# A decoder layer on one core: products with v placed by step of the group and by half of the queries

**Profile.** How to read it: one execution, slowest core, us unless ns; L and a number is a source line. 1 busy time by engine, 2 the same in 40 slices (tenths; PEclk the granted TensorE clock), 3 DMA queues, 4 the chain that set the end, 5 groups by cost and what they waited for, 6 DMA issues and landing times.

```text
span 117.7 us, 2649 instructions
## 1 busy us (share of the span) xinstructions
PE 109.5 (93%) x960; PEld 82.9 (70%) x960; DVE 91.5 (78%) x194; ACT 73.4 (62%) x161; POOL 51.2 (44%) x105
## 2 busy tenths in 40 slices
PE   5988899999999999999999999999999999999920
PEld 5945555765565455555555778999999999999910
DVE  6499999788879898898755177776986899956672
ACT  0967587697989898998867645346564435546200
POOL 7852173549997765959111000222542206322211
PEclk9999999999999999999999999999999999999995
DMA  1847799000000000000000000000000000100001
GB/s 34 246 165 251 194 408 398 9 0 0 0 6 6 0 0 6 0 0 6 0 0 0 0 6 0 0 0 0 0 6 0 3 3 6 45 0 0 6 0 45
DMA packets 2877, 5.43 MB, mean 46 GB/s; under 512 B 432, under 2 KB 2224, under 8 KB 2480
## 3 DMA queue, kind: packets, MB, share of 16 engines
q1 hardware_dynamic: 2000, 4.40, 10.8%
q10 hardware_dynamic: 864, 0.85, 2.2%
HBM read 4.99 MB, written 0.26 MB: 45 GB/s over the span
## 4 chain that ended last, share of the span: by engine, by line
PE 79%; DVE 6%; issue 5%; DMA 4%; ACT 2%; POOLq 1%; POOL 1%; DVEq 0%
PE ring L1167 21%; PE o_bank L1091 15%; PE e_bank L1184 11%; PE ring L1029 9%; PE e_bank L1063 8%; DMA x_sb<-x_rows_dram 4%; PE e_bank L946 2%; PE e_bank L1072 2%; PE e_bank L951 2%; DVE junk L680 1%; PE e_bank L947 1%; PE e_bank L1075 1%; PE e_bank L1128 1%; PE e_bank L1111 1%; PE e_bank L1149 1%
## 5 line engine op out<-in xcount | busy, mean ns | idle before, releaser
L879 DVE TENSOR_REDUCE neg_max<-ring 128x2 f32<-128x1024 f32 x32 | 38.0, 1221 | 4.3 <-PE ring L1029 4.1
L516 ACT ACTIVATE probs<-e_bank 128x512 f32<-128x512 f32 x64 | 34.3, 597 | 7.6 <-PE e_bank L1063 7.1
L409 POOL TENSOR_TENSOR x<-x,scaled 128x256 f32<-128x256 f32 x14 | 10.4, 743 | 30.3 <-ACT scaled L560 17.9
L1091 PE MATMUL o_bank<-probs,v_aug 128*32 128x256 f32 x256 | 20.2, 391 | 0.0
L1063 PE MATMUL e_bank<-q_max,k_band 32*128 32x256 f32 x128 | 19.0, 326 | 0.1
L1184 PE MATMUL e_bank<-wd_sb,ctx_sb 128*128 128x128 f32 x140 | 18.3, 274 | 0.0
L1184 PEld LDWEIGHTS e_bank<-wd_sb,ctx_sb 128*128 128x128 f32 x140 | 17.0, 191 | 0.0
L821 DVE SCALAR_TENSOR_TENSOR silu<-tanh_sb,ring 128x512 f32<-128x512 f32 x18 | 12.3, 685 | 4.7 <-ACT tanh_sb L544 4.4
L1029 PE MATMUL ring<-k_band,q_band 32*128 32x512 f32 x64 | 15.5, 493 | 0.3 <-ACT k_band L451 0.2
L829 DVE TENSOR_TENSOR ctx_sb<-ring,silu 128x512 f32<-128x512 f32 x18 | 12.4, 691 | 3.6 <-PE e_bank L1184 3.2
L560 ACT ACTIVATE scaled<-e_bank,weight 128x128 f32<-128x128 f32 x24 | 7.5, 366 | 11.8 <-PE e_bank L1184 11.8
(11 more groups left out here) (166 smaller groups left out, 198.2 us busy)
## 6 DMA issues: line engine op xcount, KB each, us to landing
wg_sb<-w_gate_dram SPq DMA_DIRECT2D x1, 1152.0 KB, 5.0
wu_sb<-w_up_dram SPq DMA_DIRECT2D x1, 1152.0 KB, 8.3
wd_sb<-w_down_dram SPq DMA_DIRECT2D x1, 1152.0 KB, 10.6
ctx_sb<-ctx_t_dram ACTq DMA_DIRECT2D x2, 256.0 KB, 5.5
flip_sb<-x_flip_dram SPq DMA_DIRECT2D x2, 128.0 KB, 5.2
x_sb<-x_rows_dram ACTq DMA_DIRECT2D x1, 128.0 KB, 4.6
x_sb<-x_rows_dram SPq DMA_DIRECT2D x1, 128.0 KB, 5.2
out_dram<-x SPq DMA_DIRECT2D x1, 128.0 KB, 1.8
```

The lines of the kernel that those rows point to most:

```text
L409: nc.gpsimd.tensor_tensor(x2_b, x2_b, scaled[:, m % 2, :], ALU.add).then_inc(added, 1)
L516: nc.scalar.activation(probs[:, w % 3, 2 * jp + half, :, :], src[:, :].rearrange("p (c t) -> p c t", c=2), ACT.Exp, scale=SCALE).then_inc( ...
L879: nc.vector.tensor_reduce(neg_max[:, g, t, 2 * jp:2 * jp + 2], ring[n % 2][:, :, :], AX.X, ALU.max, negate=True).then_inc(maxima, 1)
L1091: last = nc.tensor.matmul(o_bank[32 * j:32 * j + 32, 0:T], v_aug[:, b, 2 * cp + cc, 4 * I_OF[s] + j, :], probs[:, w % 3, j, cc, :], start= ...
```

**Starting point.**

| | before |
|---|---|
| time, median of three runs | 119.43 us |
| the profiled execution's own time | 119.45 us |
| its span | 117.7 us |
| TensorE matmuls busy | 109.5 us (93%) |
| VectorE busy | 91.5 us (78%) |
| ScalarE busy | 73.4 us (62%) |
| maxima (line 879), 32 times | 38.0 us busy, 4.3 us idle before them |
| exponentials (line 516), 64 times | 34.3 us busy, 7.6 us idle before them |
| products with v (line 1091), 256 records | 20.2 us busy, overlapping, mean 391 ns |

**Computes.**

```python
q = jnp.einsum('btd,hdk->bhtk', tgt, Wq) + bq[None, :, None, :]
k = jnp.einsum('bsd,hdk->bhsk', src, Wk) + bk[None, :, None, :]
v = jnp.einsum('bsd,hdk->bhsk', src, Wv) + bv[None, :, None, :]
scores = jnp.einsum('bhtk,bhsk->bhts', q, k) * scale       # 16 heads of width 8
weights = jax.nn.softmax(scores, axis=-1)
out = jnp.einsum('bhts,bhsk->bhtk', weights, v)
h = out.transpose(0, 2, 1, 3).reshape(B, T, H * Dh)
return h @ Wo + bo
# the experts behind it, a shared one and eight routed ones:
out = _expert(x, Wg_s, Wu_s, Wd_s)
for e in range(E_ROUTED):
    out = out + cw[..., e:e + 1] * _expert(x, Wg[e], Wu[e], Wd[e])
```

**Modification.** A table made ahead of time (`PV_AT`) says which products a step holds. `p_v` now takes a key chunk m and a half t of the queries, so each matmul has 128 moving columns in place of 256, and there are twice as many; the two halves of a chunk stand one behind the other in the table. In steps 9 to 31 the steps that hold the maxima's rows (9, 13, ...) have no product, the next has one chunk, the one behind it two, and the last one. So of four chunks two move one step later and two stay. From step 32 on each step has one chunk, as before.

```diff
--- before.py
+++ after.py
@@ -50,6 +50,21 @@
 
     u = n - 6 if n < 9 else n - 7
     return u if 0 <= u < UNITS and n != 9 else None
+
+
+def v_products():
+
+
+    at, due, done = {}, [], 0
+    for n in range(PV_LAG + 1, PV_LAG + 1 + UNITS):
+        due += [(n - PV_LAG - 1, t) for t in range(TT)]
+        room = (0, 2, 4, 2)[(n - max_step(0)) % 4] if n < STEPS_ATT else len(due)
+        at[n] = due[done:done + room]
+        done += len(at[n])
+    return at
+
+
+PV_AT = v_products()
 
 
 
@@ -1076,22 +1091,25 @@
                                             ident_r[:, :], start=False, stop=(t == TT - 1))
                 last.then_inc(slot_full, 1)
 
-            def p_v(w, cc):
-
+            def p_v(m, t):
+
+                w, cc = divmod(m, 2)
                 g, cp = divmod(w, 2)
                 b, s = divmod(g, SETS)
                 pe.wait_ge(slot_act, taken_by_act(("half", 2 * w + 1, 1)))
-                if w % 4 == 0 and cc == 0:
+                if w % 4 == 0 and cc == 0 and t == 0:
                     if w:
                         pe.wait_ge(o_moved, w // 4)
                     else:
 
                         pe.wait_ge(v_ready, 2)
+
                 for j in range(4):
-                    last = nc.tensor.matmul(o_bank[32 * j:32 * j + 32, 0:T], v_aug[:, b, 2 * cp + cc, 4 * I_OF[s] + j, :],
-                                            probs[:, w % 3, j, cc, :], start=(w % 4 == 0 and cc == 0),
-                                            stop=(w % 4 == 3 and cc == 1), tile_position=(0, 32 * j))
-                if cc == 1:
+                    last = nc.tensor.matmul(o_bank[32 * j:32 * j + 32, P * t:P * t + P],
+                                            v_aug[:, b, 2 * cp + cc, 4 * I_OF[s] + j, :], probs[:, w % 3, j, cc, P * t:P * t + P],
+                                            start=(w % 4 == 0 and cc == 0 and t == 0),
+                                            stop=(w % 4 == 3 and cc == 1 and t == TT - 1), tile_position=(0, 32 * j))
+                if cc == 1 and t == TT - 1:
                     last.then_inc(pv_done, 1)
 
             def chain_dst(kind, b):
@@ -1226,11 +1244,8 @@
                 if n == FIRST_EXPERT - 1:
                     for part in EARLY_UP[n]:
                         up(*part)
-                v = n - PV_LAG
-                if 0 <= v < UNITS and v % 2:
-                    p_v(v // 2, 0)
-                if 2 <= v <= UNITS and v % 2 == 0:
-                    p_v(v // 2 - 1, 1)
+                for part in PV_AT.get(n, ()):
+                    p_v(*part)
                 if n < FIRST_EXPERT:
                     for kind, at in zip(chain, CHAIN_AT[0]):
                         if n == at and kind is not attn_out:
```

**Predicted.** Three engines run close: VectorE needs 4.76 us of a 5.06 us cycle, ScalarE 4.74 to about 4.9. From some 1.0 us of gain about 0.6 came off for split and step 31, giving 119.0 us, range 117.8 to 120.6.

**After the run.** The edit cost 1.3% of the run time.

With the change the kernel takes 1.0129 times as long as before (95% interval 1.0103 to 1.0156): 120.95 and 121.24 us, against 119.46 us. Two further executions, of 123.47 and 124.05 us, ran at a mean granted clock of 0.961 instead of 0.995 and are left out of every comparison. The profiled execution took 120.95 us, its span is 119.2 us (before: 117.7).

A forecast was written before the change was run, and what follows sets the result against it.

The forecast's parts named there:

- The gap there should close: Attention, behind the step with the maxima's rows: without the product's 0.57 us there, VectorE's 0.30 us wait for scores should vanish.
- The step with two chunks at about 1.6 us: Attention, two steps behind the maxima's rows: the chunk taken out comes back there, making a step of about 1.6 us.
- TensorE can then be ahead of VectorE: Attention, at the two-chunk step: the next scores' buffer comes free a whole reduction early, so a small VectorE gap or none.
- ScalarE had work for 4.74 of 5.06 us: Attention cycle of four steps: eight exponentials of 0.545 us and a 0.38 us copy; about 4.9 us with the outputs' copy.
- a gain of 0.6 to 1.2 us in six cycles: Maxima steps 9 to 29: 1.8 us possible from closed gaps, but ScalarE limits it to 0.1 to 0.2 us a cycle.
- 0 to 0.08 us more a chunk for the split: Products with v in two half-column passes: 0.11 to 0.13 us estimated per pass, so 0 to 0.08 us more a chunk.
- Up to 0.5 us at the start of the chain to the experts: Step 31: two chunks stand ahead of batch 0's output transposes, so the chain starts up to 0.5 us later than possible.
- The strongest way to the other side: Short passes don't hide weight loads: chunk 0.78 us instead of 0.57, TensorE slowest at 5.3 us a cycle, time near 121.0.

**Why the prediction was wrong.**

The prediction was 119.0 us, faster, with a range up to 120.6; the kernel came out at 121.1 us, 1.3% slower. The main cause: TensorE works in program order, and in the step that holds the maxima's rows (the maxima step) the product with v had covered the time in which ScalarE still holds the PSUM bank that the next step's transposed scores need. Without it TensorE arrives early and stands there, as the next product waits its turn behind the transposed scores. The step behind the maxima's rows grew from 1.24 to 1.59 us. It is held there because the rows of the maxima take one of the three banks, so the next step needs the two that were written just before. Three measurements carry this: moving only the placement, without the split, made the kernel 1.15% slower; putting a chunk into that wait gave back 0.6 of the 1.5 us; and spreading the chunks so that no step held two, which put half a chunk more into the held step, left it 1.45% slower, with the same total gap on VectorE (0.57 us a cycle against 0.32 + 0.22).

TensorE's budget of a cycle shows it. The shortest lengths that the traces hold are 1.01 us for a step with one chunk, 1.45 with two, 0.93 for a maxima step without a product and 1.50 with one (the last two with the exponentials cut to half of the queries).

| a cycle of four steps | work | waits | sum |
|---|---|---|---|
| before | 3 x 1.01 + 1.50 = 4.53 us | 0.53 us | 5.06 us |
| changed | 1.01 + 1.45 + 1.01 + 0.93 = 4.40 us | 0.85 us | 5.25 us |

The change took 0.13 us of work off TensorE and added 0.32 us of waits: 0.58 instead of 0.23 us in the step behind the maxima's rows, 0.27 instead of 0.03 in the maxima step, and none instead of 0.27 in the other two. The waits are taken as what a step has over its shortest length, so they hold also what is lost when the second half of the transposed scores comes too late to run beside the first.

Point by point:

- "The gap there should close", as the product leaves the maxima step: right for the gap, VectorE has none behind that step. But the step fell from 1.53 to 1.20 us, not by the 0.57 us that the product takes, as it too now waits for a bank.
- The step with two chunks at about 1.6 us: it took 1.45.
- "TensorE can then be ahead of VectorE", with a small gap or none at the step with two chunks: this is the step that failed. VectorE had a gap of 0.32 us ahead of that step's maxima and of 0.22 behind them. I reasoned from the scores' buffers alone, which come free a whole reduction early, and not from the three banks of the transposed scores, which ScalarE frees. The trace of before had the sign: in the step behind the maxima's rows the transposed scores already stretched over 0.73 us, against 0.51 in the next, and by my own count ScalarE had work for 4.74 of 5.06 us. I used ScalarE only as a limit on the gain, and didn't ask what TensorE does when it arrives 0.57 us earlier at a bank that ScalarE holds. In place of a gain of 0.6 to 1.2 us in six cycles they lost 1.0, all of it behind the maxima of step 18.
- 0 to 0.08 us more a chunk for the split: right, at the low end. The chunk stayed at 0.57 to 0.58 us, and with the products split but placed as before the kernel took 0.9994 times as long as before.
- Up to 0.5 us at the start of the chain to the experts: right, 0.4 us in the trace. With the transposes put ahead of the two chunks VectorE's wait of 0.38 us was gone, but its next one was 0.38 us longer (1.07 instead of 0.69), and the kernel still took 120.9 us.
- The strongest way to the other side was placed in the split, with 0.78 us a chunk. The time it named, 121.0 us, was nearly the measured one by luck, as its mechanism was not there at all.

With the second half of the transposed scores held to 44.68 us, the product behind it starts at 45.11, though its own exponentials were done about 1.5 us earlier. The Trainium skill states in "TensorE: Matmul & The Clock Gate", "Part 3: Packing small matmuls — row/col tiling", that matmuls start and end in strict order. The trace agrees.

Settled are the whole cost of the placement and that the split costs nothing. Open is how the loss divides. The step with two chunks has a part of its own: with a chunk put into the wait, VectorE still had 0.31 us without work behind that step in each cycle, and about 0.9 us of the loss stayed. What step 31 costs the chain was only moved on by putting the transposes first. And how much would remain if the banks were never late wasn't reached: with the exponentials cut to 0.33 us the step behind the maxima's rows was still 1.43 us long, and the new placement still 0.8 us slower than the old one. A fourth bank wasn't tried.

**What to carry to other kernels.**

On an engine that works in order, an independent piece of work costs only what it has over the wait that it covers. Before moving it, ask at what the engine then arrives early, and who holds that: here taking 0.57 us out of one step shortened it by 0.33 us and lengthened the next by 0.35. And count every resource of the next piece of work: the banks that a third engine frees as well as the buffer that the gap is named after. A matmul timeline without idle time is no sign that the engine works; here four matmuls that take 0.50 us were shown over 0.99.

**What the runs showed of the hardware.**

A product in two passes of 128 columns, four column parts side by side, cost no more than with 256 columns: 0.57 to 0.58 us a chunk with sixteen records as with eight, two chunks in a row 1.01 us.

With the exponentials shortened and the new placement, the profiled execution took 119.55 us, where six others took 118.06 to 118.30. Its granted clock fell to the lower of its two levels (0.50 of 2.4 GHz, so 1.2 GHz) within the 34th microsecond of the span and was back at the end of the 37th, behind two microseconds in which TensorE was busy 0.55 and 0.73 of the time. Stretches of 1 us; the first figure behind the comma is how long TensorE's matmuls were busy, and the first behind the five engines is the granted clock:

```profile
31.00:32.00 1.00, 0.55 (x7) 0.21 (x3) 1.00 (x2) 0.64 (x2) 0.88 (x2) 1.00 0.00 0
32.00:33.00 1.00, 0.73 (x8) 0.60 (x8) 0.60 (x1) 0.28 (x2) 0.92 (x4) 1.00 0.05 16
33.00:34.00 1.00, 0.97 (x10) 0.65 (x4) 0.82 (x1) 0.78 (x3) 0.91 (x3) 0.77 0.00 0
34.00:35.00 1.00, 1.00 (x17) 0.60 (x16) 0.41 (x1) 0.59 (x1) 0.92 (x3) 0.50 0.00 0
35.00:36.00 1.00, 1.00 (x14) 0.71 (x14) 0.10 (x1) 0.00 (x0) 0.92 (x3) 0.50 0.00 0
36.00:37.00 1.00, 1.00 (x24) 0.92 (x20) 1.00 (x1) 0.66 (x2) 0.30 (x1) 0.53 0.00 0
```

A chunk took 1.01 us there (34.05 to 35.06) instead of 0.57. VectorE had gaps of 1.49 and 0.76 us behind it. The four executions of 119.5 to 119.6 us had mean clocks of 0.975 to 0.977, the six others 0.988 to 0.997. Only one of the four has a trace, so it isn't shown that the same stretch sets all four apart. Nor is it shown that the placement of the products brings it; with the old placement and the same short exponentials TensorE was idle for 0.58 of 4 us there (32 to 36), at the full clock.
